# Two GELU expert FFNs on TensorE: tokens on the partitions of the down product's result, and the output biases added as a small matmul

**Profiler page.** How to read it: one execution, slowest core, us unless ns; L and a number is a source line. 1 busy time by engine, 2 the same in 40 slices (tenths; PEclk the granted TensorE clock), 3 DMA queues, 4 the chain that set the end, 5 groups by cost and what they waited for, 6 DMA issues and landing times.

```text
span 678.4 us, 10917 instructions
## 1 busy us (share of the span) xinstructions
PE 583.1 (86%) x3344; PEld 324.5 (48%) x3344; DVE 500.8 (74%) x1171; ACT 441.0 (65%) x819; POOL 122.4 (18%) x136
## 2 busy tenths in 40 slices
PE   3993993999987999979999976686999997979996
PEld 2451872566433444435565445562344442445554
DVE  4879555745066799984996077848599999879998
ACT  6643662449748999865649457337999964457773
POOL 0003758435100000038055031300000000000000
PEclk9996896999998999989989998988999997989999
DMA  8603211000020111100000000001121111001110
GB/s 331 253 3 102 52 41 47 1 1 0 1 99 29 35 33 61 63 0 1 0 1 1 0 0 2 1 0 33 31 64 31 31 59 52 1 23 27 48 46 31
DMA packets 10637, 27.75 MB, mean 41 GB/s; under 512 B 1904, under 2 KB 4336, under 8 KB 10336
## 3 DMA queue, kind: packets, MB, share of 16 engines
q1 hardware_dynamic: 9488, 24.09, 10.5%
q0 software_dynamic: 960, 1.97, 1.2%
q10 hardware_dynamic: 144, 1.15, 0.5%
HBM read 25.10 MB, written 2.10 MB: 40 GB/s over the span
## 4 chain that ended last, share of the span: by engine, by line
PE 55%; DVE 21%; ACT 10%; issue 7%; POOL 4%; DMA 2%; DVEq 0%; POOLq 0%; ACTq 0%; SPq 0%
PE psum L709 12%; PE psum L711 11%; PE psum L710 11%; PE psum L1020 4%; PE psum L884 3%; ACT oT L2090 2%; ACT big L1885 2%; PE psum L1012 2%; DVE oT L1722 1%; PE psum L927 1%; POOL h L647 1%; POOL gate_wtd L633 1%; POOL h L659 1%; DVE w_lo L1334 1%; PE psum L717 1%
## 5 line engine op out<-in xcount | busy, mean ns | idle before, releaser
L709 PE MATMUL psum<-in_hi,w_hi 128*128 128x512 f16 x264 | 103.3, 391 | 4.3 <-DVE w_lo L1334 2.6
L710 PE MATMUL psum<-in_lo,w_hi 128*128 128x512 f16 x264 | 103.2, 391 | 0.0
L711 PE MATMUL psum<-in_hi,w_lo 128*128 128x512 f16 x264 | 102.8, 389 | 0.0
L1354 DVE TENSOR_TENSOR h_lo<-h,h_hi 128x512 f16<-128x512 f32 x128 | 86.8, 688 | 12.1 <-ACT h L1966 10.4
L1966 ACT ACTIVATE h<-psum,w_bias 128x512 f32<-128x512 f32 x128 | 86.9, 684 | 1.4 <-PE psum L711 1.2
L1964 ACT ACTIVATE h_hi<-psum,w_bias 128x512 f16<-128x512 f32 x80 | 55.2, 690 | 13.2 <-PE psum L711 11.2
L709 PE MATMUL psum<-h_hi,w_hi 128*128 128x512 f16 x128 | 49.1, 383 | 0.3
L710 PE MATMUL psum<-h_lo,w_hi 128*128 128x512 f16 x128 | 49.1, 383 | 0.0
L711 PE MATMUL psum<-h_hi,w_lo 128*128 128x512 f16 x128 | 48.9, 382 | 0.0
L2090 ACT ACTIVATE oT<-psum,small 64x512 f32<-64x512 f32 x64 | 43.5, 680 | 3.0 <-PE psum L1012 1.7
L709 PEld LDWEIGHTS psum<-in_hi,w_hi 128*128 128x128 f16 x264 | 26.4, 100 | 37.1 <-issue 11.5
(11 more groups left out here) (293 smaller groups left out, 1359.9 us busy)
## 6 DMA issues: line engine op xcount, KB each, us to landing
w_stage<-in_ffn_w SPq DMA_DIRECT2D x16, 514.5 KB, 3.6
w_stage<-in_ffn_w SPq DMA_DIRECT2D x8, 386.5 KB, 3.2
q<-in_ffn_w SPq DMA_DIRECT2D x6, 512.0 KB, 12.7
w_stage<-in_cond_w SPq DMA_DIRECT2D x2, 960.0 KB, 6.4
att_w<-in_att_w SPq DMA_DIRECT2D x1, 1120.0 KB, 10.8
att_w<-in_att_w ACTq DMA_DIRECT2D x1, 1120.0 KB, 5.8
vbd<-in_ffn_w SPq DMA_DIRECT2D x2, 512.0 KB, 16.1
small<-in_small SPq DMA_DIRECT2D x1, 578.0 KB, 3.6
```

Of the source, the lines that this page charges most:

```text
L709: mm(out, w[0], x[0], start=start, stop=False)
L710: mm(out, w[0], x[1], start=False, stop=False)
L711: return mm(out, w[1], x[0], start=False, stop=stop)
L1354: tt(h_lo[:, r, :], h32[:, r, :], h_hi[:, r, :], ALU.subtract).then_inc(s["hid"], 1)
```

**Old kernel.**

| what | before |
|---|---|
| median of three runs | 679.36 us |
| profiled execution, its time and its span | 680.17 us, 678.4 us |
| busy in the span: TensorE, VectorE, ScalarE | 583.1, 500.8, 441.0 us |
| 22 us in the second pair of layer 1's FFN (from 229 us), busy: TensorE, VectorE, ScalarE | 22.00, 20.92, 20.63 us |
| same FFN, 21 us of the first pair (from 208 us), busy: TensorE, VectorE, ScalarE | 19.68, 12.72, 19.39 us |
| copies of spread weights (L1885), all stages | 48, mean 616 ns |
| weighing (L1386), accumulating (L1345), both GELU FFNs | 32 of mean 744 ns, 30 of 684 ns |
| weighing in the gated FFN (L1380) | 64, mean 342 ns |
| clearing of the accumulator (L1422) in the chain of work that ended last | 0.91 us in each GELU FFN |
| TensorE waiting for the routing weights (L752 behind VectorE L1306), layer 1's FFN | 4.0 us, once |

**Task.**

```python
def _L1_ffn_ref(x, gate_w, w1, b1, w2, b2):
    logits = jnp.einsum('bsd,ed->bse', x, gate_w)
    probs = jax.nn.softmax(logits, axis=-1)
    topk_probs, topk_idx = jax.lax.top_k(probs, TOP_K)
    ...
    h = jax.nn.gelu(h)                                    # h = x @ w1[e] + b1[e]
    y = jnp.einsum('bskf,def,bske->bskd', h, w2, oh)
    y = y + jnp.take(b2, topk_idx, axis=0)
    return jnp.sum(y * topk_probs[..., None], axis=-2)

def moe_ff(x, w_gate, w1, b1, w2, b2):                    # layer 2
    ...
    for e in range(N_EXPERTS):
        we = jnp.sum(jnp.where(ti == e, tw, 0.0), axis=-1)
        h = jax.nn.gelu(t @ w1[e] + b1[e]) @ w2[e] + b2[e]
        out = out + we[:, None] * h
```

**Modification.** The two GELU FFNs take the form that the gated FFN has. The hidden block is the stationary operand of the down product, in four pieces of 128 tokens; VectorE multiplies each result of 128 tokens by a scalar per partition and adds it to the sums; the sums start from routing weights times bias rows, which 16 matmuls of 128 columns make; and at the end eight transposes turn the sums back. The spread, its copies, the accumulation and the clearing go. The bias rows get a DMA of their own behind the stage's start, in the gated FFN too. One of the ten conversions in a pair that ScalarE took goes to VectorE.

```diff
-AHEAD, AHEAD_OF = 4, ("wtd", "acc", "up", "act", "hid", "down", "prod", "high")
+AHEAD, AHEAD_OF = 4, ("wtd", "up", "act", "hid", "down", "prod", "high")
-HIGH_ON_ACT = (0, 2, 4, 5, 7, 8, 10, 12, 13, 15)
+HIGH_ON_ACT = (0, 2, 4, 6, 8, 10, 12, 14, 15)
...
             def load_first(st):
-                if FFN_KINDS[int(st[3])]["gated"]:
-                    free_staging(sp, st, 0)
-                    sp.dma_start(b2_rows32, dram[f"{st}_b2"]).then_inc(S[st]["b2"], 16)
...
                     load_first(st)
+                ready(sp, st)
+                sp.dma_start(b2_rows32, dram[f"{st}_b2"]).then_inc(s["b2"], 16)
...
                 def down(i, j):
...
-                    if gated:
-                        for t in range(4):
...
-                        last.then_inc(s["down"], 1)
-                        return
-                    mm3(psum[:, 4 + half, :], (w_hi[:, w0:w0 + P], w_lo[:, w0:w0 + P]),
-                        (h_hi[:, j % RING, :], h_lo[:, j % RING, :]), c == 0, c == C - 1).then_inc(s["down"], 1)
+                    for t in range(4):
+                        out = psum[:, 4 + half, t * P:(t + 1) * P]
+                        hi, lo = (h[:, j % RING, t * P:(t + 1) * P] for h in (h_hi, h_lo))
+                        mm(out, hi, w_hi[:, w0:w0 + P], start=c == 0 and t == 0, stop=False)
+                        mm(out, hi, w_lo[:, w0:w0 + P], start=False, stop=False)
+                        last = mm(out, lo, w_hi[:, w0:w0 + P], start=False,
+                                  stop=c == C - 1 and t == 3)
+                    last.then_inc(s["down"], 1)
...
-                    up(0, k, piece)
+                    up(0, k)
                     if k == at["transpose"]:
                         transpose_weights(st)
-                    if gated and k == at["spread"]:
+                    if k == at["spread"]:
                         bias_sums()
-                    piece()
...
-                if gated:
-                    turn_sums()
+                turn_sums()
...
                 def weigh(i, y):
...
-                    dve.wait_ge(*s.at("acc", 4 * i + y - 1))
-                    w = wide[:, bass.ds(2 * i + slot, 1), half * HALF:(half + 1) * HALF].rearrange("p a t -> p (a t)")
-                    stt(wtd[:, half, :], psum[:, 4 + half, :], w_bias[:, slot * 12:slot * 12 + 1], w,
-                        ALU.add, ALU.mult).then_inc(s["wtd"], 1)
+                    dve.wait_ge(*s.at("wtd", 4 * i + y - 1))
+                    for t in range(4):
+                        a = sums[:, 4 * half + t, :]
+                        last = stt(a, psum[:, 4 + half, t * P:(t + 1) * P],
+                                   w_token[:, 4 * half + t, bass.ds(2 * i + slot, 1)], a, ALU.mult, ALU.add)
+                    last.then_inc(s["wtd"], 1)
...
-                if gated:
-                    dve.wait_ge(*s.at("b2_hi", 1))
-                    stt(b2_lo, b2_rows32, WSCALE, b2_hi, ALU.mult, ALU.subtract).then_inc(s["b2_lo"], 1)
-                else:
-                    dve.memset(acc[:, :], 0.0)
+                dve.wait_ge(*s.at("b2_hi", 1))
+                stt(b2_lo, b2_rows32, WSCALE, b2_hi, ALU.mult, ALU.subtract).then_inc(s["b2_lo"], 1)
                 router_top(st)
                 router_mask(st)
                 router_weights(st)
-                if gated:
-                    chain.done(ts(w_token, r8(9), 1.0 / WSCALE, None, ALU.mult))
+                chain.done(ts(w_token, r8(9), 1.0 / WSCALE, None, ALU.mult))
...
-                tt(resid[:, lo], resid[:, lo], acc[:, lo], ALU.add).then_inc(res["out"], 1)
-                weigh(last_pair, 3)
-                dve.wait_ge(*s.at("wtd", 2 * EXPERTS))
-                chain.wait()
-                tt(resid[:, hi], resid[:, hi], wtd[:, 1, :], ALU.add).then_inc(res["out"], 1)
+                for half, cols in enumerate((lo, hi)):
+                    dve.wait_ge(*s.at("spread", 3 + half))
+                    tt(resid[:, cols], resid[:, cols], psum[:, 6 + half, :], ALU.add).then_inc(res["out"], 1)
...
-                elif not kind["gated"]:
-                    chain.done(fn(w_bias[:, bias:bias + 1], w_stage[:, base + n:base + n + 1], ACT.Copy, scale=WSCALE))
...
-                        if not gated and first and k >= at["spread"] and done < 2 * EXPERTS:
-                            n = min(at["pieces"], 2 * EXPERTS - done)
-                            spread(st, done, n)
-                            done += n
```

More of the change, by code:

```diff
@@ L216, in signals_of @@
         steps, n = ffn_steps(st), 1 if cond else EXPERTS // 2
-        wide = 8 if cond else 4 if gated else 2 * EXPERTS
+        wide = 8 if cond else 4
         second = 0 if cond else n
         outs = 0 if cond else 2 * EXPERTS
-        sums = 0 if gated else max(outs - 1, 0)
-        return dict(logits=1, lg_sb=1, ex=1, w16=1, wT=1, wTsb=1, spread=wide, spread_sb=2 if gated else wide, split=1,
-                    b2=16 if gated else 0, b2_hi=int(gated), b2_lo=int(gated),
+        return dict(logits=1, lg_sb=1, ex=1, w16=1, wT=1, wTsb=1, spread=wide, spread_sb=wide if cond else 2, split=1,
+                    b2=0 if cond else 16, b2_hi=int(not cond), b2_lo=int(not cond),
                     w_dma0=16 * n, w_dma1=16 * second, w_hi0=2 * n, w_hi1=2 * second, w_split0=2 * n,
                     w_split1=2 * second,
-                    gate=steps if cond or gated else 0, up=steps, act=steps, hid=0 if cond else steps, down=steps, wtd=outs, acc=sums,
+                    gate=steps if cond or gated else 0, up=steps, act=steps, hid=0 if cond else steps, down=steps, wtd=outs,
                     weighed=steps if cond else 0, down_w=int(cond),
@@ L717, in bridge, with keep_clock @@
                     mm(psum[:, bank, :], ident16[:, 0:P], in_hi[:, 0:HALF], start=True, stop=True)
-            def keep_clock(n):
+            def keep_clock(n, bank):
                 for _ in range(n):
-                    mm(psum[:, 6, :], ident16[:, 0:P], h_hi[:, 0, :], start=True, stop=True)
+                    mm(psum[:, bank, :], ident16[:, 0:P], h_hi[:, 0, :], start=True, stop=True)
             def condition_logits():
@@ L774, in ffn, with up @@
                 at = interleave(st)
-                def up(i, k, between=lambda: None):
+                def up(i, k):
                     slot, half, c = k // (2 * C), (k // C) % 2, k % C
@@ L790, in up @@
                             .then_inc(s["gate" if gated and u == 0 else "up"], 1)
-                        if u < len(banks) - 1:
-                            between()
                 def down(i, j):
@@ L1229, in _ @@
                 if family(st) == "moe" and st != stages[0]:
-                    keep_clock(16 if st[:4] == "cond" else 4)
+                    spare = 0 if st[:4] == "cond" else 6
+                    keep_clock(16 if st[:4] == "cond" else 4, spare)
                 if family(st) != "norm":
@@ L1233, in _ @@
                 if family(st) == "moe" and st != stages[0]:
-                    keep_clock(5)
+                    keep_clock(5, spare)
                 if use_rel and st == stages[0] and st[:4] != "cond":
@@ L1324, in ffn @@
                 at = interleave(st)
-                wide = big[:, :].rearrange("p (e t) -> p e t", e=8)
                 links = 0 if gated else per - len(HIGH_ON_ACT)
-                acc = DST[st]
                 def low_half(slot, part, i):
@@ L1335, in low_half @@
                         w_hi[:, at + lo:at + hi], ALU.mult, ALU.subtract).then_inc(s[f"w_split{slot}"], 1)
-                def accumulate(i, y):
-                    if gated:
-                        return
-                    half = y % 2
-                    dve.wait_ge(*s.at("wtd", 4 * i + y + 1))
-                    dve.wait_ge(*s.at("acc", 4 * i + y - 1))
-                    a = acc[:, half * HALF:(half + 1) * HALF]
-                    tt(a, a, wtd[:, half, :], ALU.add).then_inc(s["acc"], 1)
                 def hidden(i, k):
@@ L1400, in step @@
                         if first:
-                            dve.wait_ge(*s.at("spread_sb", min(y, 1) + 1 if gated else y + 1))
+                            dve.wait_ge(*s.at("spread_sb", min(y, 1) + 1))
                         weigh(i, y)
@@ L1405, in step @@
                         weigh(i - 1, y)
[L1406 to L1411, removed]
                     for slot, part, nxt in lows_at(kind, k, first, last):
@@ L1425, in ffn @@
                 router_weights(st)
-                if gated:
-                    chain.done(ts(w_token, r8(9), 1.0 / WSCALE, None, ALU.mult))
+                chain.done(ts(w_token, r8(9), 1.0 / WSCALE, None, ALU.mult))
                 for k in range(per):
                     step(0, k, first=True)
-                if not gated:
-                    dve.wait_ge(*s.at("spread_sb", 2 * EXPERTS))
                 base = chain.n
@@ L1446, in ffn @@
                 for k in range(per, per + WEIGH):
-                    if weighed_at(kind, k) is not None and weighed_at(kind, k) < 3:
```

(28 more changed lines are left out.)

**After the run.** Run time went down by 0.8%.

The changed kernel takes 674.38 us (median of seven runs, 671.56 to 675.53), beside 679.11 us for the kernel before (seven runs, 676.85 to 682.01). The ratio is 0.992, with a 95% interval of 0.9892 to 0.9948: faster by 0.8%. A second comparison on another occasion gave 0.9897 (0.9858 to 0.9936), 675.32 against 680.86 us. The ratios are worked out from the single runs, without runs in a slower state, and so are not quotients of these medians. The profiled execution took 674.53 us, its span 672.7 us.

The account below looks back on a forecast made before the run. TensorE was taken to bound the two GELU FFNs. Per FFN -5.8 + 0.9 + 1.3 - 0.45 + 1.05 = -3.0 us, for two -6.0 us, gave 673.4 us, range 669.8 to 677.4 us.

Parts of the forecast that it names:

- TensorE bounds the GELU FFNs: Both GELU FFNs: TensorE sets the time, busy 22.00 us in 22 us of a later pair, VectorE 20.92, ScalarE 20.63.
- The spread of the routing weights is the main cause: First pair of each GELU FFN: removing the spread's matmuls and waits for ScalarE's copies saves 5.8 us.
- The bias matmuls cost 0.9 us: First pair of each GELU FFN: 16 matmuls of 128 columns replace the spread, about 0.056 us each, 0.9 us.
- The down product costs 1.3 us more: All 64 steps of a GELU FFN: 12 matmuls of 128 columns take 0.67 us against 0.65, 1.3 us lost.
- The head saves 0.45 us: Start of each GELU FFN: the 0.91 us clearing goes, two small operations come, about 0.45 us saved.
- The tail loses 1.05 us: End of each GELU FFN: last weighing to residual add's end takes 2.56 us against about 1.5, 1.05 us lost.
- The other side, VectorE falling behind by 1 us a pair and late bias rows: GELU FFNs' pairs lose about 1 us each on VectorE, three heads 1 us each: 684 us; chance of slower 0.06.

**Why the prediction came out right.**

The time, 674.38 us, is 4.7 us below that of before; 673.4 us, 6 us below, had been predicted. The main cause is the one that was named: TensorE is busy without a gap, and it no longer spreads the routing weights, which had cost it over 5 us in each FFN. That the total came so close is in part luck: the FFNs won 8.6 us and not 6, because their ends gained where a loss was forecast, and 2.9 us were lost in the stages behind them, of which the sum held nothing; half of that is shown to be the change's, the conditioner's 1.3 us.

- **TensorE bounds the GELU FFNs: right.** It is busy 22.00 of 22 us in a later pair after the change too, and with the down product alone put back to three matmuls of 512 columns the steps go from 1.318 back to 1.295 us, but for two of 50.
- **The spread of the routing weights is the main cause: right.** The prediction gave it 5.8 us in each FFN, less 0.9 us for the bias matmuls that take its place. With the 16 spread matmuls and their copies put back alone, the nine steps of the first pair that hold them went from 13.74 to 18.69 us (from 13.72 to 18.90 in layer 2), and the kernel to 683.0 us beside 681.4 for the kernel before (ratio 1.0043, against 0.992 with the change whole): all of the gain is gone. With the matmuls put back without their copies the nine steps took 17.18 us in layer 2, so that of the 5.2 us there 3.5 are the matmuls and 1.7 are TensorE's waits for ScalarE.
- **The bias matmuls cost 0.9 us: right at full clock.** In an execution with all nine steps at full clock these took 12.75 us, which is 9 x 1.318 + 0.9, and 4.7 us less than the 17.47 us of before. In the profiled execution the bias matmuls and the up product ahead of them ran partly at half clock, and the nine steps took 13.74 us; before, the half-clock stretch of this stage lay ahead of them.
- **The down product costs 1.3 us more: right.** 50 later steps went from 64.75 to 65.90 us; over 64 steps that pace makes 1.5 us. The Trainium skill, page "TensorE: Matmul & The Clock Gate", section "Wait — 56ns, not 53.3ns?", gives full-clock matmuls a spacing of N columns at 2.4 GHz plus about 2.5 ns each. The trace agrees: 0.67 us for twelve of 128 columns is 56 ns each, and the wide ones are 216 ns apart; nine more matmuls at 2.5 ns make 0.023 us a step, as measured.
- **The head saves 0.45 us: mis-sized.** VectorE's chain from its first conversion to the last of the routing weights fell from 8.65 us (197.23 to 205.88) to 7.84 us (197.34 to 205.18), 0.8 us, because only the bias rows' split stands in the clearing's place ahead of it. What the stage saw of it by the fifth up product was 1.65 us in layer 1 and 0.40 us in layer 2, as the half-clock stretch fell differently.
- **The tail loses 1.05 us: this step failed.** The prediction compared two lengths, from the last weighing to the end of the residual add: 2.56 us in the gated FFN, about 1.5 us in the GELU one. But in the kernel before the last weighing itself came late: VectorE still had to end an accumulation and do two residual adds after TensorE's last matmul. From that matmul to the end it was 3.10 us before and 2.61 us after in layer 1: half a microsecond won, and not one lost. In layer 2 the profiled execution won the same 0.47 us, and so did two others; in three more, where the last transposes ran at half clock, it was under 0.1 us.
- **Left out: a stage that the diff touches only by a bank number.** The 16 idle matmuls ahead of layer 3's conditioner, which only keep TensorE busy, used to run under VectorE's tail. Now they queue behind the transposes of the sums, and hold up the router (the matmuls of the routing logits): it started 3.61 us behind the stage's first conversion (4.70 in a second profile) instead of 2.11, and the stage took 35.45 us (36.64 in the second) instead of 34.12. With those 16 taken out and nothing else changed, it started at 2.14 us and the stage took 33.09 us.
- **The other side, VectorE falling behind by 1 us a pair and late bias rows: not seen.** VectorE's busy time in a later pair fell (20.92 to 20.22 us in 22), and TensorE had no gap there; only with the faster, wide down product did TensorE wait for VectorE, 0.12 us in each of two steps of an FFN. The bias rows landed 1.7 us behind the issue of their DMA, and VectorE's split of them (at 200.41 us in layer 1) waited for nothing.

The sum by the traces: -4.70 and -3.91 us in the two FFNs, +1.33 in the conditioner, +1.09 between the FFNs and +0.47 in the gated FFN, which gives the 5.7 us by which the spans differ (678.4 and 672.7). The +1.09 and the +0.47 are not shown to be the change's: in seven executions of kernels with the same code there, the changed one and variants of its FFNs and conditioner, the stretch between the FFNs took 159.9 to 163.2 us (161.5, 161.6, 163.0 and 163.0 us in the four whose code is the same from the start to there), and the gated FFN 79.3 to 80.3 us.

**What to carry to other kernels.**

Where one engine is busy without a gap, its smallest extra work is time: 16 small broadcasts that had to be copied out of PSUM cost 5 us in each FFN, half as much again as the 3.5 us of their matmuls alone. Price a tail from the last matmul, and list what the next engine still has in its queue before it comes to that result; the length of the last instructions alone misleads. When work is appended to an engine at the end of a stage, look at what that engine does next: fillers that were free under another engine's tail can land on the path.

**What the runs showed of the hardware.**

The lower clock falls differently from one execution to the next, and on a kernel of this length that is worth microseconds. In the stretch between the FFNs TensorE drops from 2.4 to 1.2 GHz, half of its clock, in several places. At the place shown here it had in both kernels just waited 0.99 us for VectorE (to 341.32 us before and 336.21 us after). Granted clock (the column behind GpSimd's), before:

```profile
344.00:347.00 3.00, 3.00 (x18) 1.93 (x16) 2.89 (x5) 1.24 (x2) 1.85 (x3) 0.70 0.00 0
```

And after, at the same place in the stage:

```profile
339.00:342.00 3.00, 3.00 (x10) 1.45 (x8) 2.90 (x6) 0.54 (x1) 1.85 (x3) 0.50 0.00 0
```

Summed over half-microsecond windows (each counted by twice what its granted clock lacks to 1), the stretch had 10.2 us at half clock and took 159.9 us in two of the runs, 13.2 us and 160.45 us in the kernel before, 17.1 us and 161.5 to 163.0 us in four others, 20.5 us and 163.2 us in one. The code there is the same in all eight. The sum alone does not fix the length: at 17.1 us it was 161.5, 161.6, 163.0 and 163.0 us. The Trainium skill, page "TensorE: Matmul & The Clock Gate", section "What's actually happening", says of the start of a kernel that the number of its slow matmuls differs between runs. These runs show the like in the middle of a kernel.
